# Value products of two attentions issued for four heads at a time instead of two

**Profile.** The page is one execution under the profiler, slowest core; times in us unless marked ns, Lnnn a source line. Parts: engine busy times, 40 slices in busy tenths (PEclk is TensorE's granted clock), DMA queues, the critical chain, the costliest instruction groups (busy, mean ns, idle before and its releaser), DMA issues. The chain is left out here.

```text
span 1087.7 us, 17123 instructions
## 1 busy us (share of the span) xinstructions
PE 812.5 (75%) x5646; PEld 680.6 (63%) x5647; DVE 579.8 (53%) x1144; ACT 322.7 (30%) x573; POOL 241.1 (22%) x219
## 2 busy tenths in 40 slices
PE   3677877977887888878779764039999999999700
PEld 2556566675684675666666633029999999999600
DVE  3547467466466575574574433664443444434365
ACT  3315424443352353253344321102222222222100
POOL 3020011020020010010010200797653600000185
PEclk9778787985986986888878767559999999999955
DMA  7920000010010000000000000435331110111154
GB/s 281 408 95 20 2 25 20 1 40 6 1 43 1 17 26 1 24 19 1 14 20 0 30 2 15 148 120 185 112 112 34 34 38 30 39 34 34 44 160 125
DMA packets 39503, 64.16 MB, mean 59 GB/s; under 512 B 4640, under 2 KB 24752, under 8 KB 39472
## 3 DMA queue, kind: packets, MB, share of 16 engines
q1 hardware_dynamic: 31024, 36.22, 9.6%
q0 software_dynamic: 7040, 25.30, 7.1%
q10 hardware_dynamic: 1408, 2.23, 0.6%
HBM read 33.33 MB, written 30.28 MB: 58 GB/s over the span
## 5 line engine op out<-in xcount | busy, mean ns | idle before, releaser
L491 POOL TENSOR_TENSOR xrstd<-xvare,minus_half 128x2 f32<-128x2 f32 x8 | 5.7, 718 | 411.5 <-DVE xvare L829 411.5
L1584 DVE SCALAR_TENSOR_TENSOR gated<-tanh_g,gate_ps 128x688 f32<-128x688 f32 x39 | 34.0, 871 | 97.4 <-ACT tanh_g L1502 97.4
L1502 ACT ACTIVATE tanh_g<-gate_ps 128x688 f32<-128x688 f32 x39 | 29.0, 743 | 171.9 <-PE gate_ps L1668 171.9
L1420 POOL TENSOR_TENSOR expert_lo<-raw_expert,expert_hi 128x2752 fp32r<-128x2752 f32 (+2 forms) x24 | 77.4, 3250 | 0.0
L804 DVE TENSOR_TENSOR masked<-mid_ps,mask 128x384 f32<-128x384 f32 x64 | 35.6, 557 | 73.6 <-PE bank L1136 62.8
L1441 POOL DMA_INDIRECT back<-slots_y,back_row x32 | 31.0, 970 | 177.5 <-DMA slots_y<-yg 169.7
L1701 PE MATMUL bank<-expert_hi,hiddenT_hi 128*128 x234 | 66.3, 312 | 1.1 <-ACT hiddenT_hi L1506 1.1
L630 ACT ACTIVATE probs<-gate_ps 128x512 f32<-128x512 f32 x64 | 38.2, 597 | 94.3 <-PE up_ps L1237 92.0
L1701 PE MATMUL bank<-expert_lo,hiddenT_hi 128*128 x234 | 58.9, 281 | 0.0
L1668 PE MATMUL gate_ps<-expert_hi,xgT_hi 128*128 x156 | 54.7, 351 | 2.4 <-ACT xgT_hi L1498 1.3
L1668 PE MATMUL up_ps<-expert_hi,xgT_hi 128*128 x156 | 53.7, 344 | 0.0
(11 more groups left out here) (352 smaller groups left out, 2505.7 us busy)
## 6 DMA issues: line engine op xcount, KB each, us to landing
slots_x<-zeros SPq DMA_DIRECT2D x8, 2048.0 KB, 19.0
raw_expert<-in_L_ffn_Wg_dram POOLq DMA_DIRECT2D x8, 688.0 KB, 4.7
raw_expert<-in_L_ffn_Wu_dram POOLq DMA_DIRECT2D x8, 688.0 KB, 5.7
raw_expert<-in_L_ffn_Wd_dram POOLq DMA_DIRECT2D x8, 640.0 KB, 6.6
xg<-slots_x SPq DMA_DIRECT2D x39, 128.0 KB, 2.0
slots_y<-yg SPq DMA_DIRECT2D x39, 128.0 KB, 1.7
x_in<-in_x_dram SPq DMA_DIRECT2D x8, 256.0 KB, 2.7
x_dram<-x ACTq DMA_DIRECT2D x8, 256.0 KB, 2.1
```

The costliest lines, as they stand in the source:

```text
L1420: nc.gpsimd.tensor_tensor(expert_lo[rows, slot, part], w[rows, part], expert_hi[rows, slot, part].bitcast(F32), ALU.subtract).then_inc(exp ...
L1502: nc.scalar.activation(tanh_g[:], gate_ps[:, :, 0:HF], ACT.Tanh, scale=0.5).then_inc(tanh_g_ready, 1)
L1584: V.scalar_tensor_tensor(out=gated[:], in0=tanh_g[:], scalar=1.0, in1=gate_ps[:, :, 0:HF], op0=ALU.add, op1=ALU.mult).then_inc(gated_ready, 1)
```

**Starting point.**

| | before |
|---|---|
| time, median of 3 | 1088.89 us (1088.76 to 1091.29) |
| profiled execution, its own time | 1089.5 us |
| span of its profile | 1087.7 us |
| TensorE matmul busy | 812.5 us, 75% |
| TensorE weight load busy | 680.6 us, 63% |
| VectorE busy | 579.8 us, 53% |
| ScalarE busy | 322.7 us, 30% |
| mean granted TensorE clock | 0.827 |

**Computes.**

```python
# flow attention, for each batch and head
out = causal_dot_product(q * (sink_incoming / normal)[..., None], k,
                         v * source_competition[..., None]) * sink_allocation[..., None]
# causal_dot_product: out[l] = q[l] . sum_{j<=l} k[j] v[j]^T
...
# cross attention, for each batch and head
scores = jnp.einsum('bhqd,bhkd->bhqk', qh, kh) * scale
attn = jax.nn.softmax(scores, axis=-1)
out = jnp.einsum('bhqk,bhkd->bhqd', attn, vh)
```

**Change tried.** The value products (`cross_mix` and `flow_apply`) are issued once for four heads, after the scores of every second pair, and no longer for two heads after the scores of every pair. Scores stay in pairs, and the numbers of buffers and all waits of the other engines are as before.

```diff
-                def flow_apply(b, p):
+                def flow_apply(b, q):
 
-                    if p == 0:
+                    if q == 0:
                         pe.wait_ge(v_comp_ready, count(b, 1, 1))
-                    for h in (2 * p, 2 * p + 1):
+                    for h in range(4 * q, 4 * q + 4):
                         pe.wait_ge(masked_ready, count(b, H, h + 1))
                         mm(head_place((0, 1), h, 0, L), v_comp[:, h, :],
                            masked[:, h % 4].rearrange("p m l -> p (m l)")[:, 0:L], start=True, stop=False)
-                    for h in (2 * p, 2 * p + 1):
+                    for h in range(4 * q, 4 * q + 4):
                         mm(head_place((0, 1), h, P, L), v_comp[:, H + h, :],
...
-                def cross_mix(b, p):
+                def cross_mix(b, q):
 
                     for j in range(NI):
-                        for h in (2 * p, 2 * p + 1):
+                        for h in range(4 * q, 4 * q + 4):
                             if j == 0:
                                 pe.wait_ge(probs_ready, count(b, H, h + 1))
                             last = mm(head_place((5, 7), h, 0, L), xv[:, j * H + h, :], probs[:, h % 4, j, :],
...
-                        if 1 in lags and p > 0:
-                            cross_mix(b - 1, p - 1)
-                        if 0 in lags and p > 0:
-                            flow_apply(b, p - 1)
+                        if 1 in lags and p > 0 and p % 2 == 0:
+                            cross_mix(b - 1, p // 2 - 1)
+                        if 0 in lags and p > 0 and p % 2 == 0:
+                            flow_apply(b, p // 2 - 1)
```

**Predicted.** It took TensorE, never waiting long before, to become part of a chain with the masks, 4.43 us per four heads against 4.50. The sum was 1088.9 - 1.5 + 8, about 1095 us, range 1076 to 1121.

**Outcome.** Change in run time: +2.6%.

The changed kernel takes 1118.89 us (median of 4, 1114.77 to 1119.30) against 1089.15 us (median of 4): slower, ratio 1.026 with a 95% interval of 1.0233 to 1.0288. The profiled execution is the quickest of the four, 1114.77 us at a mean clock of 0.816; the other three had 0.808 or 0.809.

The account below looks back on a forecast made before the run.

Parts of the forecast that it names:

- Four column groups work at once: Value products: four heads take 1.63 us instead of 3.26, removing up to 1.63 us per four heads from TensorE.
- The new cycle: Four heads in rounds with both attentions: masks, score pass, issue, value block and releases in a chain, 4.43 us against 4.50.
- A gain of 1.5 us over seven rounds: Rounds with both attentions, 3 cycles each: the shorter full-clock chain saves about 1.5 us in all.
- half clock in one cycle of about every second round: Seven rounds: a late half-clock cycle costs about 2.3 us more, in about half of them; 8 us in all.
- Seven rounds with both attentions carry the sum: The total counts only the 7 rounds with both attentions: 1088.9 - 1.5 + 8, about 1095 us.
- The ring of the masks: Four mask buffers hold one group of four, so masks and products wait for each other; cycle 4.43 us.
- the exponentials' ring: ScalarE's exponentials form a ring similar to that of the masks, slightly shorter and freed earlier; no size given.
- The other side, 1077 us: Clock rises as early as before; half-clock openings save about 1.7 us in each of 7 rounds; chance of faster 0.33.

**Why the direction was right and the size was not.**

The main cause of the loss is that four buffers hold one group of four heads. The masks and exponentials of the next heads then can't start before the value products of the four heads ahead have read the buffers, and TensorE and the two engines that read its scores take turns. With eight buffers of each kind and the products still in fours the kernel took 1083.0 us instead of 1118.9, while eight buffers with products in pairs took 1088.4, the time of the kernel before. The buffers are not all of it: in the two rounds that have one attention only, the products in fours stayed near half clock with eight buffers too (0.53 and 0.56 for 0.78 and 0.80) and still cost 1.9 of 5.6 us and 2.4 of 7.1 us.

- *Four column groups work at once, so the products of four heads cost what two cost.* Right: the cross products of four heads took 0.89 us where those of two had taken 0.88, and with eight buffers the whole block of value products of four heads took 1.65 us to the next scores (said: 1.63). The Trainium skill, "TensorEngine Tiling (Array Packing)", section "Theoretical Speedup", gives a factor of up to four where the small dimension is at most 32; the trace agrees as far as it goes, four heads in the time of two. The Trainium skill, on the same page, section "PSUM Bottleneck", adds that tiling does not speed up the reading of PSUM; so it is here, two masks take 1.02 us in both kernels.
- *The new cycle is a chain of value block, masks, scores, masks and scores: 4.43 us at full clock against 4.50 before.* Right in kind, short in size. The chain is in the trace in that order and took 5.06 us in five of the seven rounds with both attentions (6.1 and 5.8 us in the other two, at a clock of 0.72 and 0.71). The 5.06 us are: 1.81 from the products' start to the first mask (said: 1.63 and a release), 1.02 of masks, 0.54 to the next masks (said: 0.38 and a release), 1.02 of masks, 0.05, and 0.62 of scores, by then at half clock (said: 0.28). The releases and the score pass, which took 0.48 us here, were under-sized by about 0.3 us together, and the scores at half clock added the other 0.3.
- *A gain of 1.5 us over seven rounds, and then half clock in one cycle of about every second round, 8 us.* This is the mis-sized term for these rounds: 6.5 us were forecast, 12.6 us were lost. Every one of the seven rounds had a first cycle of 6.3 us that began at half clock, and in five of them the clock fell again near the end: the last interval between blocks of value products took 4.5 us there and 3.3 us in the other two. Ahead of one such fall TensorE had worked at a granted clock of 1.00 with waits of up to 0.64 us between its matmuls. The Trainium skill, "TensorE: Matmul & The Clock Gate", section "A second HAM failure mode: psum-queue depth-cycling", tells of a bf16 kernel whose frequent short idles between groups of matmuls made the clock swing between its two levels; the trace agrees, with 0.74 to 0.75 in these rounds for 0.81 to 0.87 before. How much the clock took by itself stays open here: extra matmuls that raised it to 0.80 won back 0.6 us of the 1.8 a round while adding work.
- *Seven rounds with both attentions carry the sum.* This step failed. The sum left out the first and the last attention round, which have one attention only, and these two lost 5.6 and 7.1 us, half of the 25.3 us. There no second attention fills the turns, and TensorE ran at a clock of 0.53 and 0.50 instead of 0.78 and 0.80. In the flow-only round at least 3.0 of the 5.6 us were half clock: 32 extra matmul records in TensorE's waits brought the clock back to 0.78 and the stage to 18.1 us, while 15 left the clock at 0.53 and the stage at 21.2 us.
- *The ring of the masks (its four buffers filled, read and freed in turn) sets the cycle; the exponentials' ring is slightly shorter and freed earlier.* The order is right: in the changed kernel the flow scores start within 0.06 us of the masks' end, and the cross scores, released by the exponentials, about half a microsecond before them. But the masks' ring alone does not make the seven rounds longer: with the flow products alone in fours (1094.0 us) or the cross products alone in fours (1099.8 us) those rounds took 21.2 and 21.0 us, no more than before. Only both rings together cost them 1.8 us.
- *The other side, 1077 us, if the clock rose as early as before and the opening gained.* It did not happen: the first value block of a round with both attentions began 5.05 us after the first scores instead of 3.25, and half clock held into the next cycle. With eight buffers the opening was as late and the rounds were still 1.6 us shorter than before.

The range held the time by 2 us, and that is partly luck: half of the loss came from two rounds that the sum put at nothing, and its upper end, 1121 us, was not worked out from any term. The predicted 1095 us was 24 us too low, about 13 us of it by the two rounds that were not counted and about 6 us by the seven rounds. Of the other 5 us, 4.1 are the distance from the profiled execution to the median, which lies in no profile.

**What to carry to other kernels.**

Count the buffers when a consumer's group grows: if the group fills all of them, the producer of the next group runs after the consumer and no longer beside it, and that can cost more than the consumer gains. Here, at full clock for the most part, four heads took 5.06 us with four buffers and 3.95 us with eight, where two pairs had taken 4.50 us. Price a change in every stage it touches: the rounds in which a loop fills and drains, with nothing else to hide a wait, were two of nine and made half of the loss. When waits of TensorE are added, read the granted clock of the stretch before and after, since the same matmuls may then also take longer; here the two rounds with one attention ran near half clock even with eight buffers.

**What the runs showed of the hardware that was not expected.**

Added matmuls shortened a stage: in the flow-only round 32 more matmul records (129 for 97) raised the granted clock from 0.53 to 0.78 and cut it from 21.2 to 18.1 us; 15 more (112) left it at 0.53 and 21.2 us. And in a round with both attentions of the changed kernel the clock fell from 2.4 to 1.2 GHz at about 448.2 us, after a stretch at full clock (442.0 to 448.1) in which TensorE's matmuls were busy 3.99 of 6.10 us and no wait between them was longer than 0.64 us.
